# Wavelet attention kernel: score maximum and subtraction in one operation each, spectral copies and coarse side work at other steps

### What does this kernel compute?

```python
for axis in (1, 2):
    X = _layernorm(x, g, b)
    Q, K, V = X @ wq + bq, X @ wk + bk, X @ wv + bv        # 4 heads of 32
    A = softmax(einsum(Q, K) * KD ** -0.5, axis=-1)        # along the axis
    x = einsum(A, V).reshape(B, H, W, HEADS * KD) @ wp + bp
...
mixed = jnp.einsum('gd,bhwdc->bhwgc', mix_ws[l], hp_g)     # three detail bands mixed
hp_out = hp + gain * attention(mixed)
cur = _idwt2(jnp.concatenate([cur, hp_out], axis=-1))
...
trend = _moving_average(x, 25)
out = trend + irfft(einsum('bmnc,cmk->bknc', rfft(x - trend)[:, :64], W))
```

### What was edited?

For a fine unit VectorE now takes one maximum and one subtraction over all 1024 columns, where it took each in two halves; semaphore counts follow. ScalarE's copy of the transposed weights is one operation over both banks in the steps in which it also copies tokens, and stays in two otherwise. The two spectral products are made at the starts of steps 0 and 2 (before: 1 and 2), and ScalarE copies them within steps 0 and 1, ahead of the exponentials; before, it copied them at the starts of steps 1 and 2. The first mixture of ScalarE moves from step 1 to 2, the weight copies from steps 0, 1 to 1, 2, the work of the coarse level from steps 6 to 8 to steps 6, 8, 10, with its first terms in three steps, its mixtures two steps later, and the mirrored mode weights from steps 17, 19, 21 to 29, 31, 33.

```diff
-BAND_MIX_STEPS = {1: 1, 2: 16}
+BAND_MIX_STEPS = {1: 2, 2: 17}
-QUARTER_STEPS = {16: 0, 17: 1, 18: 2, 19: 3}
+COARSE_WORK_STEPS = {6: 0, 8: 1, 10: 2}
+COARSE_TERM_STEPS = {11: 0, 13: 1, 15: 2}
+QUARTER_STEPS = {18: 0, 19: 1, 20: 2, 21: 3}
-COARSE_MIX_STEPS = {10: (0, 1), 11: (0, 2), 12: (1, 1), 13: (1, 2), 14: (2, 1), 15: (2, 2)}
+COARSE_MIX_STEPS = {12: (0, 1), 13: (0, 2), 14: (1, 1), 15: (1, 2), 16: (2, 1), 17: (2, 2)}
-SPECTRAL_STEPS = {1: 0, 2: 1}
-FIRST_WEIGHT_STEPS = {0: (0, 1), 1: (2, 3)}
+SPECTRAL_STEPS = {0: 0, 2: 1}
+SPECTRAL_COPY_STEPS = {0: 0, 1: 1}
+FIRST_WEIGHT_STEPS = {1: (0, 1), 2: (2, 3)}
-MIRROR_STEPS = {17: 1, 19: 2, 21: 3}
+MIRROR_STEPS = {29: 1, 31: 2, 33: 3}
...
 # VectorE, scores_less_max(u)
-                if seg.fine:
-                    for half in range(2):
-                        slots = slice(2 * half, 2 * half + 2)
-                        nc.vector.tensor_reduce(most[:, slots], src[:, slots], AX.X, ALU.max).then_inc(s_max, 1)
-                        dve.wait_ge(s_max, 2 * u + half + 1)
-                        if u >= 2 and half == 0:
-                            dve.wait_ge(s_pt, u - 1)
-                        nc.vector.tensor_tensor(dst[:, slots], src[:, slots], wide[:, slots], ALU.subtract).then_inc(s_sub, 1)
-                else:
...
+                nc.vector.tensor_reduce(most, src, AX.X, ALU.max).then_inc(s_max, 1)
+                dve.wait_ge(s_max, u + 1)
+                if u >= 2:
+                    dve.wait_ge(s_pt, u - 1)
+                nc.vector.tensor_tensor(dst, src, wide, ALU.subtract).then_inc(s_sub, 1)
...
-                coarse_work(n - COARSE_STEP)
+                if n in COARSE_WORK_STEPS:
+                    coarse_work(COARSE_WORK_STEPS[n])
...
 # ScalarE, copy_transposed(u)
+                if pair_at(u + 2, TOKENS) is not None:
+                    copy(to, src).then_inc(s_ptc, 2)
+                    return
                 for upper in range(2):
...
+                    copy(to[:, upper], src[:, upper]).then_inc(s_ptc, 1)
...
 # ScalarE, unit_step(n), after copy_tokens and ahead of deviations and exponentials
+                if n in SPECTRAL_COPY_STEPS:
+                    copy_spectral(SPECTRAL_COPY_STEPS[n])
...
-                if n == COARSE_STEP + 3:
-                    act.wait_ge(s_cbands, 1)
-                    copy(mixed_coarse[:, 0], bands_coarse[:, 0], 0.25).then_inc(s_cmixed, 1)
-                    for g in range(BANDS):
-                        first_terms(bands_coarse[:, 1], mixed_coarse[:, 1 + g], 1, g).then_inc(s_cmix0, 1)
+                if n in COARSE_TERM_STEPS:
+                    g = COARSE_TERM_STEPS[n]
+                    if g == 0:
+                        act.wait_ge(s_cbands, 1)
+                        copy(mixed_coarse[:, 0], bands_coarse[:, 0], 0.25).then_inc(s_cmixed, 1)
+                    first_terms(bands_coarse[:, 1], mixed_coarse[:, 1 + g], 1, g).then_inc(s_cmix0, 1)
...
             for n in range(-4, STEPS):
-                if n in SPECTRAL_STEPS:
-                    copy_spectral(SPECTRAL_STEPS[n])
                 unit_step(n)
```

More of the change, by code:

```diff
@@ L937, in unit_step @@
                     last.then_inc(s_mneg, 1)
-                if n == min(FIRST_WEIGHT_STEPS) - 1:
+                if n == 0:
                     center_weights(HIGH)
@@ L1089, in exponentials @@
                 part = prob[:, u % 2, 0:segment_of(u).columns]
-                act.wait_ge(s_sub, 2 * u + 2)
+                act.wait_ge(s_sub, u + 1)
                 nc.scalar.activation(part, part, ACT.Exp).then_inc(s_exp, 1)
@@ L1098, in copy_transposed @@
                 size = segment_of(u).columns
+                to = prob_t[:, u % 2, 0:size].rearrange("p (k upper q) -> p upper k q", upper=2, q=HALF)
+                src = ps_turned(u)[:, 0:2, 0:size // 2].rearrange("p upper (k q) -> p upper k q", q=HALF)
+                if pair_at(u + 2, TOKENS) is not None:
+                    copy(to, src).then_inc(s_ptc, 2)
+                    return
                 for upper in range(2):
-                    copy(prob_t[:, u % 2, 0:size].rearrange("p (k upper q) -> p upper k q", upper=2, q=HALF)[:, upper],
-                         ps_turned(u)[:, upper, 0:size // 2].rearrange("p (k q) -> p k q", q=HALF)).then_inc(s_ptc, 1)
+                    copy(to[:, upper], src[:, upper]).then_inc(s_ptc, 1)
             def copy_attended(u):
@@ L1115, in copy_attended, with copy_spectral @@
                          ps_u.rearrange("p (w h q) -> p h w q", h=HEADS, q=seg.queries)).then_inc(s_uc, 1)
+            def copy_spectral(g):
+                act.wait_ge(s_spec, g + 1)
+                copy(spectral[:, 4 * g:4 * g + 4].rearrange("p c t -> p (c t)"), ps_spectral(g)).then_inc(s_firstspec, 1)
             def deviations(p):
@@ L1162, in unit_step @@
                     copy(own, own, 0.25).then_inc(s_cscaled, 1)
-            def copy_spectral(g):
-                act.wait_ge(s_spec, g + 1)
-                copy(spectral[:, 4 * g:4 * g + 4].rearrange("p c t -> p (c t)"), ps_spectral(g)).then_inc(s_firstspec, 1)
             for n in range(-4, STEPS):
-                if n in SPECTRAL_STEPS:
-                    copy_spectral(SPECTRAL_STEPS[n])
                 unit_step(n)
@@ L1284, in scores @@
                 else:
-                    pe.wait_ge(s_sub, 2 * u)
+                    pe.wait_ge(s_sub, u)
                 for group in range(g.groups):
@@ L1309, in transposed_weights @@
                 elif u == STEPS - 1:
-                    pe.wait_ge(s_sub, 2 * STEPS)
+                    pe.wait_ge(s_sub, STEPS)
                 elif u >= 2:
```

### Where does the old version spend its time?

One profiled execution on the slowest core, in us unless ns is written; L12 is line 12 of the kernel. 1 busy time (PEld: TensorE's weight loads), 2 busy tenths in 40 slices (PEclk: granted clock), 3 DMA queues, 4 the chain that ended last, 5 costly groups with the idle time before them and its releaser, 6 DMA issues.

```text
span 295.3 us, 11524 instructions; the slowest of 8 cores (291.4 to 295.3 us)
## 1 busy us (share of the span) xinstructions
PE 258.0 (87%) x4680; PEld 225.7 (76%) x4680; DVE 231.3 (78%) x428; ACT 190.5 (64%) x408; POOL 146.2 (50%) x230
## 2 busy tenths in 40 slices
PE   0777869989769999999999999999999999988883
PEld 0667758877658878898898877889898888777872
DVE  1898736989996998797768879748787899994762
ACT  2943564676765786856766778876678876757221
POOL 4372522557343556565464554646556585523231
PEclk9995966979988999999999999999999999999999
DMA  7970000072110110101111222122212321222203
GB/s 140 212 130 2 2 2 2 0 144 34 16 20 0 22 20 13 19 9 22 20 18 17 48 41 48 42 49 45 45 48 55 70 36 23 36 37 57 43 21 144
DMA packets 36960, 12.96 MB, mean 44 GB/s; under 512 B 32075, under 2 KB 34635, under 8 KB 36908
## 3 DMA queue, kind: packets, MB, share of 16 engines
q1 hardware_dynamic: 36620, 12.19, 20.8%
q10 hardware_dynamic: 288, 0.03, 0.1%
HBM read 6.71 MB, written 4.19 MB: 37 GB/s over the span
## 4 chain that ended last, share of the span: by engine, by line
PE 30%; DVE 15%; issue 3%; ACT 3%; DMA 1%; SPq 1%; POOL 0%; POOLq 0%
PE ps_pair L1273 6%; PE ps_out L1362 6%; PE ps_score L1299 6%; PE ps_pair L1343 6%; DVE row_max L797 5%; DVE prob L801 4%; PE ps_out L1317 2%; DVE by_head L831 2%; ACT prob L1091 2%; PE ps_score L1425 1%; DVE x_var L819 1%; PE ps_pair L1257 1%; ACT u_t L991 1%; DVE att_coarse L876 1%; PE ps_score L1230 1%
## 5 line engine op out<-in xcount | busy, mean ns | idle before, releaser
L1273 PE MATMUL ps_pair<-z_t,w_score 128*128 128x128 f32 x384 | 59.1, 301 | 8.7 <-ACT u_t L991 8.0
L1299 PEld LDWEIGHTS ps_score<-z_t,q_t 32*128 32x128 f32 (+1 forms) x1664 | 48.8, 183 | 19.6 <-issue 19.1
L797 DVE TENSOR_REDUCE row_max<-ps_score 128x8 f32<-128x512 f32 x72 | 49.1, 682 | 15.6 <-PE ps_score L1299 15.6
L991 ACT ACTIVATE prob_t<-ps_out 128x512 f32<-128x512 f32 (+1 forms) x94 | 45.7, 539 | 23.8 <-PE ps_out L1317 23.6
L1273 PEld LDWEIGHTS ps_pair<-z_t,w_score 128*128 128x128 f32 x384 | 50.1, 204 | 13.0 <-issue 10.6
L1299 PE MATMUL ps_score<-z_t,q_t 32*128 32x64 f32 (+2 forms) x1664 | 54.8, 272 | 4.9 <-ACT mode_dft L991 2.8
L1362 PE MATMUL ps_out<-w_out,u_t 128*128 128x132 f32 x384 | 53.3, 284 | 1.6 <-ACT prob_t L991 0.8
L801 DVE TENSOR_TENSOR prob<-ps_score,row_max 128x512 f32<-128x512 f32 x72 | 49.8, 692 | 5.5 <-PE ps_out L1317 3.1
L1362 PEld LDWEIGHTS ps_out<-w_out,u_t 128*128 128x128 f32 x384 | 49.1, 198 | 2.0 <-ACT u_t L991 1.0
L1091 ACT ACTIVATE prob<-prob 128x1024 f32<-128x1024 f32 (+1 forms) x48 | 45.1, 940 | 7.7 <-DVE prob L801 6.4
L676 POOL TENSOR_TENSOR head_pairs<-by_head 128x256 f32<-128x256 f32 x47 | 37.7, 802 | 13.3 <-DVE by_head L831 13.1
(11 more groups left out here) (112 smaller groups left out, 309.2 us busy)
## 6 DMA issues: line engine op xcount, KB each, us to landing
x_rows<-in_x SPq DMA_DIRECT2D x8, 256.0 KB, 6.8
fine<-out_ring SPq DMA_DIRECT2D x48, 32.0 KB, 2.0
x_in<-fine SPq DMA_DIRECT2D x24, 64.0 KB, 2.6
out<-row_diffs SPq DMA_DIRECT2D x4, 256.0 KB, 3.2
x_rows<-fine_out SPq DMA_DIRECT2D x12, 64.0 KB, 2.5
fine_out<-out_ring SPq DMA_DIRECT2D x44, 16.0 KB, 1.5
coarse_rows<-low SPq DMA_DIRECT2D x4, 128.0 KB, 3.5
x_rows<-high SPq DMA_DIRECT2D x2, 256.0 KB, 4.2
```

Of the source, the lines that this page charges most:

```text
L797: nc.vector.tensor_reduce(most[:, slots], src[:, slots], AX.X, ALU.max).then_inc(s_max, 1)
L991: copy = lambda out, src, scale=1.0: nc.scalar.activation(out, src, ACT.Copy, scale=scale)
L1273: last = mm(out, w_score[:, g.weights, head], tokens, start=True, stop=True)
L1299: last = mm(ps_score[rows, s, to:to + g.length], q_t[chans, u % 2, asking], z_t[chans, p % 2, keys], start=True, stop=True)
```

### How fast was the old version?

| | before |
|---|---|
| time, median of 3 (lowest to highest) | 296.99 us (296.12 to 297.73) |
| the profiled execution | 297.12 us, span 295.3 us on the slowest core (291.4 to 295.3) |
| TensorE busy | 258.0 us, 87% |
| VectorE busy | 231.3 us, 78% |
| ScalarE busy | 190.5 us, 64% |
| GpSimd busy | 146.2 us, 50% |
| mean granted TensorE clock of the cores | 0.959 to 0.972 |

### What was expected?

The bound differs by stage: TensorE from about 120 to 240 us, VectorE from 52 to 111 us, TensorE waits in the head. Terms 3.5 + 2.6 + 1.8 + 0.8 = 8.7 us take 297.0 to 288.3 us, range 283.5 to 293.5.

### Faster or slower?

Faster: a run takes 3.2% less time than it did.

| | before | after |
|---|---|---|
| time, median (lowest to highest) | 296.81 us (296.12 to 297.73) | 287.49 us (285.87 to 288.97) |
| the profiled execution, span of its slowest core | 297.12 us, 295.3 us | 285.87 us, 284.1 us |
| VectorE busy, instructions | 231.3 us, 428 | 223.8 us, 356 |
| ScalarE busy | 190.5 us | 189.1 us |
| TensorE busy | 258.0 us | 253.1 us |

The ratio of after to before is 0.9683, 95% interval 0.9624 to 0.9742: 9.4 us less on 296.8, where 288.3 us had been predicted. The profiled execution is the fastest of the four of the changed kernel; in the other three the mean granted clock of the cores was 0.968 to 0.994.

The account below looks back on a forecast made before the run.

Parts of the forecast that it names:

- The size of the joined operations: VectorE's maximum and subtraction over 1024 columns: the pair 2.45 us instead of about 2.73, 0.26 us saved per fine unit, 36 units.
- 2.6 us in the units where VectorE is full (6 to 15): From 52 to 111 us, VectorE nearly full: the joined operations save 2.6 us over some ten units.
- 1.8 us at the end: Six units with synthesis work near the end, plus the last unit: the joined operations save 1.8 us together.
- shorter VectorE work gains nothing from about 120 to 240 us: From about 120 to 240 us TensorE is the bound, so shorter VectorE work gains nothing there.
- The moved mirrored weights: Six mirror operations of 718 ns, moved into the TensorE-bound stretch of about 120 to 240 us, should fit there.
- The head term: First steps: earlier spectral copy and product free up to 3.05 + 2 us of TensorE waits; counted as 3.5 us.
- a risk alone: First steps: shifted waits keep TensorE at its lower clock longer, two more stretches giving 299 us; slower given 0.05.
- The 0.8 us for spread coarse work and moved mirrors: Spreading the coarse work and removing the mirrors from steps 17 to 21 adds perhaps 0.8 us.

### Why was the prediction right, and where it missed?

The time fell from 296.8 to 287.5 us (ratio 0.9683, 0.9624 to 0.9742), and 288.3 was predicted, in the range. The gain has two causes, and each was shown by itself. The maximum and subtraction in one operation each, put alone into the kernel before, gave 292.7 us, which is 4.3 less than 297.0; taken out of the changed kernel they cost 5.0. The new order of the first steps alone gave 293.3 us, 3.6 us less than before by the ratio (4.0 by the medians). (A unit is the work of one of the 48 steps; a fine unit has 1024 columns of scores.)

**The size of the joined operations was right.** The prediction took 0.26 us for a fine unit, from 684 ns for a copy of 512 columns and 425 for one of 256 (its own figures, 2.73 less 2.45, would give 0.28). Measured: 1218 and 1225 ns instead of twice 682 and 692, where the second maximum began about 0.08 us before the first subtraction ended: 2.47 us for a unit instead of 2.73. By the Trainium skill (VectorE: DVE Perf Modes, "The TRN2 errata — SBUF-src ops pay a fixed extra latency per instruction") a float32 tensor_tensor add takes (N + 151)/0.96 ns, checked there at 512 and 2048 columns; worked out from it, 1224 ns is the estimate for 1024. The subtraction of this trace took 1225 ns, though it reads its scores from PSUM.

**Where it counted was half wrong, and the errors cancelled.** Predicted were 2.6 us in the units where VectorE is full (6 to 15) and 1.8 us at the end, 4.4 together, and nothing elsewhere; 4.3 to 5.0 were measured. Cores at full clock show where, with the two halves and without: 1.4 us from unit 6 to 16, 1.3 to 1.4 in the five units from 42 to 47, but also 1.1 us from unit 0 to 6 and 1.4 to 1.6 from unit 16 to 42. The prediction had said that shorter VectorE work gains nothing from about 120 to 240 us, since TensorE is the bound there. That step failed: with the joined operations put alone into the kernel before, units 16 to 42 took 120.1 us instead of 121.6. That the total came out is partly luck.

**The moved mirrored weights were not free.** The prediction said that they should fit beside TensorE's work in later units. With joined operations, units 24 to 32 took 37.2 us with the mirrors there and 36.7 without; with two halves 38.0, against the 37.3 of before: 0.5 to 0.7 us.

**The head term, 3.5 us, came out at 3.6 to 4.0, but its mechanism was only half told.** The prediction named one wait of 3.05 us, for ScalarE's second spectral copy, with work ahead of that copy, and one product moved into an earlier wait; of these 5 us it took 3.5 by a rough discount, and part of the agreement is luck. With that copy alone moved forward, the wait was gone, but TensorE waited 2.83 us instead of 0.7 for the next copy in ScalarE's order, the tokens'. With the first mixture (1.15 us) moved out of the way as well, that wait was 1.8 us; from the scores of unit 2 to those of unit 3 the kernel before and these two took 8.9, 6.9 and 5.5 us. So what bound TensorE there was the whole of ScalarE's work up to the tokens' copy, not the one semaphore that the trace showed. The times fell to 296.1 and 294.4 us, by less than these differences. With the copy alone moved, units 0 to 6 were 3.1 us shorter, and units 6 to 12 were 2.8 us longer, with 6.8 to 10.2 us at the lower clock on all eight cores where three had 6.8 before.

**The clock was counted as a risk alone, and it was a large part of the gain.** Before, every core had 15.6 to 21.1 us at half the full clock between the scores of unit 0 and unit 6, that is at 1.2 instead of 2.4 GHz; on every core the longer fall, of 10.2 or 13.7 us, began within TensorE's wait of 3.05 us for ScalarE or at most 1.6 us behind it. In one execution of the kernel with the new first steps, the cores at full clock needed 29.2 us from unit 0 to 6 and those with 10.2 us at the lower level 31.6 to 32.0, so 2.4 to 2.8 us more. The changed kernel kept the clock on six of eight cores in the profiled execution, its fastest, and needed 28.1 us, where before it was 36.6 in the median. Of those 8.5 us, 1.1 are the joined operations (29.2 to 28.1 us at full clock). The rest is divided by an estimate, since no core of before kept its clock. The lower level cost 0.27 us for each us at it in the kernel with the new first steps alone (10.2 us made 2.7) and 0.34 with the joined operations alone (35.6 us with 15.7 at it in the median, 32.6 with 7.0). By these, the 16.4 us of before are 4.4 to 5.6 us, and 1.8 to 3.0 are left to the new order at full clock. The Trainium skill (TensorE: Matmul & The Clock Gate, "Part 1: The HAM clock gate (the "warmup" mystery)") says that the gate follows how busy the array has been recently, and that where a run's transitions fall varies from run to run. This case agrees: the changed kernel with coarse work and mirrors put back has the same first steps, and had 10.2 us at the lower clock on three of its cores.

**The 0.8 us for spread coarse work and moved mirrors were not there.** With them back at their old steps the kernel took 288.0 us, ratio 0.9694 against 0.9683. The spread saves 2.9 us in units 6 to 12, of which 1.7 at full clock (31.8 to 30.1 us). It gives 2.5 back in units 12 to 16, where ScalarE's coarse terms stand ahead of a copy for which TensorE waits 1.10 us; on five of eight cores a stretch of 3.4 us at the lower clock follows. A further 0.9 us goes in units 16 to 32.

What stays open: the two parts alone multiply to 0.974, the whole change has 0.968. The intervals allow both that this is chance and that some 1.8 us come from the parts together. The traces point to the clock in units 6 to 12, which all eight cores lost for 3.4 us or more with either part alone and one core lost in the whole change, where the coarse work is spread too. The joined copy of transposed weights on ScalarE (1020 ns instead of two in about 1.08 us) was not tried alone, nor was the spectral product's new place.

### What carries over to other kernels?

A wait names the instruction that came last, not the work that made it late. Before one takes a wait's length as a gain, one should follow the awaited engine's own queue to the next thing that the waiting engine needs from it, and ask how late that will be. Where VectorE handles the same data in pieces and nobody uses the first piece early, joining the pieces saves the fixed part of each operation (here one maximum of 1218 ns instead of two of 682). Most of that is worth only as much as the stages hold in which VectorE sets the pace, but here it gained a little also where TensorE was the bound (1.5 us of 121.6). A wait of TensorE of a few microseconds can cost again as much in clock behind it, on some cores and runs and not on others: here 3.05 us of wait were followed by 10 us or more at the lower clock, an estimated 3 us. So a change that takes a wait away should be judged by several cores and executions, and by the units behind it too.

### What did the runs show of the hardware that was not expected?

The price of the lower clock in a kernel with many waits was less than half of the time spent at it, and it differed by stretch. In units 0 to 6 it was a quarter to a third: 10.2 us at the lower level made them longer by 2.7 us, 17.1 us by 4.6 us (29.2, 31.9 and 33.8 us, cores of one execution with the new first steps alone), and with the joined operations alone 8.7 us more at it came with 3.0 us more. In units 6 to 12 of the kernel before it was 0.4 (6.8 us at it, 35.6 to 35.8 us instead of 32.9 to 33.0). In units 12 to 16 of the changed kernel it was close to a half (3.4 us at it, 21.2 to 21.4 us instead of 19.7). That the other engines' work hides the rest is likely, and was not tested.

The granted clock of a stretch is not always one that was recorded. On core 5 of the changed kernel eight matmuls took 2.05 us, as long as others at the lower clock, in a stretch whose granted clock is shown as 1.00; at full clock the same eight took 1.16 us. This core's records of the clock begin at 25.0 us. The timeline, and the stretch by busy time:

```profile
20.32 2.05 PE L1272 MATMUL ps_pair<-z_t,w_score 128*128 128x128 f32 x8 [0.56 <-ACT z_t L1070]
...
26.47 1.16 PE L1272 MATMUL ps_pair<-z_t,w_score 128*128 128x128 f32 x8
```

```profile
20.00:22.00 2.00, 1.68 (x8) 1.71 (x9) 2.00 (x3) 0.45 (x2) 1.73 (x2) 1.00 0.00 0
```

So a count of time at the lower clock from the granted clock alone can be too low. With the joined operations alone it makes one core look as if it had kept its clock in the first steps (32.6 us from unit 0 to 6), while its score matmuls took 1.99 us instead of 1.12 for the first 7.0 us. The durations of one form of matmul are worth a look beside the clock.
